# Leaving out the two idle products of each tick of the first step in an attention and feed-forward kernel

## What was changed

`WARM_PARTS` names the parts of a first-step tick in which one idle product is issued. It becomes empty, so these 32 products are no longer issued. The other 44, the scores, the turns and everything else stay as they are.

```diff
 WARM_FIRST = 14
 WARM_TURN = 12
-WARM_PARTS = (0, 2)
+WARM_PARTS = ()
```

## The computation

```python
x = x + xattn(layernorm(x), ctx, ctx)      # causal, 16 heads, softmax(q k^T * 32**-0.5) v
x = x + ffn(layernorm(x), w_gate, w_up, w_down)

def ffn(x, w_gate, w_up, w_down):
    gate = einsum('bsd,hd->bsh', x, w_gate)
    up = einsum('bsd,hd->bsh', x, w_up)
    return einsum('bsh,dh->bsd', silu(gate) * up, w_down)
```

## The kernel as it stood

| what | value |
| --- | --- |
| time, median of three runs | 1328.31 us (1323.55 to 1329.35) |
| the profiled execution: its own time, its span | 1325.08 us, 1323.3 us |
| granted TensorE clock, mean of the span | 0.995 |
| granted clock, 15 to 30, 30 to 45, 45 to 60 us | 0.89, 0.77, 1.00 |
| granted clock, 42 to 44 us | 1.00 |
| TensorE busy, 15 to 30, 30 to 45, 45 to 60 us | 11.16, 9.93, 12.65 us |
| VectorE busy in the same stretches | 11.47, 11.13, 10.21 us |
| TensorE busy share of the whole span | 97% |
| idle products (L788) in the trace | 71 products and 76 weight loads, starting between 2.1 and 59.5 us |

### Profiler output for the unedited kernel

How to read it: one execution, slowest core, us unless ns; L and a number is a source line. 1 busy time by engine, 2 the same in 40 slices (tenths; PEclk the granted TensorE clock), 3 DMA queues, 4 the chain that set the end, 5 groups by cost and what they waited for, 6 DMA issues and landing times.

```text
span 1323.3 us, 23546 instructions
## 1 busy us (share of the span) xinstructions
PE 1289.1 (97%) x7719; PEld 1070.4 (81%) x7724; DVE 869.8 (66%) x2462; ACT 575.2 (43%) x1218; POOL 426.2 (32%) x464
## 2 busy tenths in 40 slices
PE   6789999999999999999999999999999999999998
PEld 3589878888888888888888888888888888888898
DVE  6777767676676766776676766767667776653312
ACT  5445444553455425544445525554254443421111
POOL 7679722332223312333123222333122331211111
PEclk9899999999999999999999999999999999999999
DMA  9599879795896959887698957979499875942353
GB/s 356 174 327 301 265 224 221 171 223 144 200 222 162 211 154 233 187 193 176 182 210 182 210 142 200 219 171 206 155 226 200 190 185 160 185 112 98 134 193 131
DMA packets 270744, 259.28 MB, mean 196 GB/s; under 512 B 183072, under 2 KB 213280, under 8 KB 270624
## 3 DMA queue, kind: packets, MB, share of 16 engines
q1 hardware_dynamic: 247744, 236.13, 68.1%
q10 hardware_dynamic: 22880, 21.65, 7.0%
HBM read 149.42 MB, written 20.97 MB: 129 GB/s over the span
## 4 chain that ended last, share of the span: by engine, by line
PE 89%; DVE 2%; DMA 2%; POOL 1%; SPq 1%; issue 1%; ACT 0%; ACTq 0%; DVEq 0%; POOLq 0%
PE gate_ps L945 26%; PE up_ps L945 26%; PE down_ps L923 25%; PE pv_ps L871 5%; PE score_ps L841 4%; PE turn_ps L809 2%; DMA x_in<-x_dram 1%; DMA raw<-p_parts 1%; DMA raw<-gu_dram 1%; SPq L540 1%; PE pt_ps L852 1%; PE up_ps L923 0%; DVE x_pairs L1158 0%; POOL gu_lo L1411 0%; PE turn_ps L891 0%
## 5 line engine op out<-in xcount | busy, mean ns | idle before, releaser
L1402 POOL TENSOR_TENSOR h_lo<-h_full,h_hi 128x512 fp32r<-128x512 f32 (+1 forms) x128 | 156.8, 1225 | 530.9 <-ACT h_hi L1312 530.9
L1235 ACT ACTIVATE probs<-probs,neg_max 128x128 f32<-128x128 f32 x502 | 206.0, 450 | 214.2 <-DVE neg_max L1080 207.5
L1312 ACT ACTIVATE h_hi<-h_full 128x512 fp32r<-128x512 f32 (+1 forms) x144 | 84.2, 585 | 344.4 <-DVE h_full L1142 343.3
L945 PE MATMUL gate_ps<-yt_hi,gu_hi 128*128 128x512 f32 (+1 forms) x576 | 213.7, 371 | 4.6 <-DVE h_full L1134 4.6
L945 PE MATMUL gate_ps<-yt_lo,gu_hi 128*128 128x512 f32 (+1 forms) x576 | 212.6, 369 | 0.0
L945 PE MATMUL up_ps<-yt_hi,gu_hi 128*128 128x512 f32 (+1 forms) x576 | 212.0, 368 | 0.0
L945 PE MATMUL up_ps<-yt_lo,gu_hi 128*128 128x512 f32 (+1 forms) x576 | 211.9, 368 | 0.0
L945 PE MATMUL gate_ps<-yt_hi,gu_lo 128*128 128x512 f32 (+1 forms) x552 | 208.9, 378 | 0.0
L945 PE MATMUL up_ps<-yt_hi,gu_lo 128*128 128x512 f32 (+1 forms) x552 | 208.0, 377 | 0.0
L923 PE MATMUL down_ps<-dn_hi,h_lo 128*128 128x512 f32 x498 | 198.3, 399 | 0.0
L923 PE MATMUL down_ps<-dn_hi,h_hi 128*128 128x512 f32 x498 | 197.3, 396 | 0.7
(11 more groups left out here) (128 smaller groups left out, 1988.9 us busy)
## 6 DMA issues: line engine op xcount, KB each, us to landing
gu_lo<-gu_lo_dram SPq DMA_DIRECT2D x128, 512.0 KB, 4.6
dn_lo<-dn_lo_dram SPq DMA_DIRECT2D x64, 512.0 KB, 3.9
stacks<-split SPq DMA_DIRECT2D x342, 64.0 KB, 2.5
stacks<-split ACTq DMA_DIRECT2D x318, 64.0 KB, 3.2
out_dram<-x_pairs SPq DMA_DIRECT2D x32, 256.0 KB, 4.5
x_in<-x_dram SPq DMA_DIRECT2D x15, 512.0 KB, 3.8
ctx_in<-ctx_dram SPq DMA_DIRECT2D x15, 512.0 KB, 4.8
raw<-gu_dram SPq DMA_DIRECT2D x14, 512.0 KB, 7.1
```

What stands on the lines that cost most here:

```text
L945: mm = pe.matmul((gate_ps, up_ps)[u][:, columns(step)], gu_lo_of(i, a)[:, u, k] if term == 2 else gu_hi[:, a, u, k], (yt_lo if term == 1 e ...
L1235: act.activation(p, p, ACT.Exp, bias=neg_max[:, heads(i, t) % 3, tile:tile + 1], scale=-1.0).then_inc(exp_done, 1)
L1312: act.activation(h_hi[:, j % per, columns(step)], h_full[:, j % 2, columns(step)], ACT.Copy).then_inc(h_hi_done, 1)
L1402: pool.tensor_tensor(h_lo[:, j % per, columns(step)], h_full[:, j % 2, columns(step)], h_hi[:, j % per, columns(step)].bitcast(F32), ALU.s ...
```

## Timing with the edit

Change in run time: +0.32%.

The kernel takes 1329.10 us after the change and 1324.86 us before it, medians of 15 runs each: 4.2 us more, ratio 1.0032 with a 95% interval of 1.0022 to 1.0043.

What follows compares the result with a forecast made beforehand. The prediction took a loop of TensorE, ScalarE and VectorE to set the first step's pace. Lower clock cost up to 6.4 us, part hidden, and 1 us came off: +3 us, 1331 us, range 1325.5 to 1336.

Steps and rivals of the forecast that it cites:

- At full clock the products lie in slack: First step, plain ticks: TensorE waits for VectorE's split anyway, so leaving the 32 products out takes almost nothing off the loop.
- The clock falls in more of the first step: First step: without the products TensorE does less in every tick, so the lower clock, 0.50, was expected in more of it.
- The price: First-step ticks falling to the lower clock: 10 x 0.4 + 2 x 1.2 = 6.4 us if all fell, part hidden behind VectorE.
- About 1 us comes off in the group ticks: Ticks with group scores, TensorE back to back: some tenths of a microsecond per group saved, an estimated 1 us in all.
- A delay of the first step arrives at the end: First step's end is on the chain of waits and later steps are full of TensorE work, so delay should reach the end.
- The other side: First-step loop: without the products VectorE alone sets the pace at either clock; 1 to 2 us off, 1326.5 us; no chance given.

## Review

### Why the prediction was right, and which of its terms was off

The main cause: without the idle products TensorE does less in the ticks of the first step, the granted clock stands at 0.50 (1.2 GHz) for a good part of them, and the work that hides behind no wait gets slower, above all the scores and turns of a group of four heads. In the two traces it is 3.4 us more from the first head's turn to the first turn of the normalised rows (47.20 us before, 50.60 us after), and the kernel takes 4.2 us more (1324.86 to 1329.10 us). In the traces that turn comes 4.62 us later (61.24 to 65.86 us), but 1.2 us of it arise ahead of the first product that was left out. That it is the products' work and no other effect of their absence was shown by leaving them in place at 16 columns instead of 512: 5.2 us slower than before (1324.72 to 1329.93 us). That a late first step reaches the end was shown by adding 28 idle products at its end with the ticks untouched and the clock at 0.995: 4.6 us put in, 5.2 us measured. With the products doubled the clock held at 0.99 to 1.00 from 15 to 45 us, and the time was that of before (ratio 1.0000).

The forecast was a loss of 3 us, to 1331 us, where 4.2 us were lost; the direction was right and the size near. The 1328.31 us then known of before lie 3.5 us above its median of 15 runs, 1324.86 us; the base was too high and the loss too low, and in the 1331 us the two partly cancel, which is luck. Point by point:

- *At full clock the products lie in slack.* Right. A plain tick waits for VectorE's split of the head before, and without the products that wait grew from 9.0 to 13.8 us in total; the ticks got no shorter for it.
- *The clock falls in more of the first step.* Right: 0.89, 0.77 and 1.00 in the stretches from 15, 30 and 45 us on became 0.73, 0.73 and 0.67. From 0 to 15 us 1.00 became 0.85 too, but there the clock was at 0.50 already from 11 us on, ahead of the first product that was left out.
- *The price: ten plain ticks at 0.4 us and two group ticks at 1.2 us, 6.4 us at most, about half of it paid.* The total was near, but its terms were mis-sized, the plain ticks too high and the group ticks too low; that they make up for each other is luck, and the half was an estimate without a row. By the turns of the heads in the two traces, the 4.62 us are made of 1.2 us up to the first head (14.04 to 15.26 us), of 3.0 us in the four later group ticks, those in which TensorE has the scores of four heads to do (12.47 to 15.47 us in all), where the sum had 2.4, and of only 0.4 us in all 13 plain ticks together, where it had 4.0. The 1.2 us are no term that the sum forgot: up to there both kernels issue the same, and with the ticks of before and a delay added only at the end of the step the first head's turn came at 15.07 us. Before, three of the four group ticks, not two, had their scores at the full clock (about 0.28 us a product); after, none had (0.41 us). The one at 37.11 us before was at the lower clock already and lost nothing; the last, from 47.12 us before and 49.57 us after, alone lost 1.9 us. In some plain ticks the clock was as good as before or better, so that they gave back what the others lost.
- *About 1 us comes off in the group ticks.* Not to be seen, since they run at the lower clock. The doubled products, of which two more took such a tick from 2.77 to 2.98 us, put it at 0.2 us a tick, 0.8 us in four, near the estimate.
- *A delay of the first step arrives at the end.* Right, by the run with a delay alone (4.6 us put in, 5.2 us measured). The two profiled executions seemed to say otherwise, 4.62 us late at 61 us and 0.8 us at the end. They are one draw each: from the first turn of normalised rows to that of the next step took 98.6 us before and 95.1 us after, and in the runs with other products it took 95.6 us (doubled), 96.1 us (delay), 96.9 us (16 columns), 97.4 us (products kept only behind the group scores) and 98.4 us (kept only ahead of them), with no order by how late the first step was. Before had the longest of all, with a load of x of 8.72 us.
- *The other side: VectorE alone sets the pace at either clock, and 1 to 2 us come off.* It did not happen: in a group tick TensorE's work stands back to back, and half the clock goes into the time. For the plain ticks it was nearly so: 0.4 us more in 13 of them.

The Trainium skill's page "TensorE: Matmul & The Clock Gate", section "What's actually happening", says that the slow clock is the state TensorE is in by itself and that activity releases it. The traces here agree: 0.50 to 0.77 from 15 to 60 us with 16-column products, 0.99 to 1.00 with the full products doubled.

One more reading stays open. I had thought that the products just ahead of the group scores were the ones that count. With only these kept the kernel was 1.7 us slower than before, and with only the other half kept 1.6 us; their intervals overlap. Which product holds the clock up at which place was not settled, and the executions differ in it.

### What to carry to other kernels

An idle product in a gap of TensorE is free where the engine would have waited anyway. What the clock that it holds is worth shows where TensorE works without waits (here 3.0 us in four ticks, against 0.4 us in the other 13); judge it by the granted clock of that stretch and by the ticks that run back to back, not by the busy time that it adds. An effect of a few us at the start of a kernel is read at a fixed instruction where the stage ends, and its worth at the end from many runs, since a single pair of traces can differ by as much in a later stage. The stretch ahead of the first changed instruction is compared too: what differs there is not the change's.

### What the runs showed of the hardware

- The granted clock of one and the same kernel is not fixed. From 11 to 12.5 us, where TensorE has the scores and turns of the first group in all the kernels here, it was 1.00 in the profile of before, 0.90 with the delay added later, and 0.50 in the profile after the change. With the products kept only ahead of the group scores, the mean clock of an execution went from 0.985 to 0.995, and the time with it, from 1331.26 to 1325.01 us. Over the 99 executions whose clock is known, all kernels but the one with the added delay, time and mean clock go together with a correlation of -0.84, about 5.5 us for 0.01 of the mean clock. By that line the step from a mean of 0.994 (20 runs of before) to 0.9865 (15 runs after) is worth 4.1 us, near the 4.2 us measured; these runs are among the 99, so that is no independent check. With each set's own mean taken off the correlation is -0.76, at about 7 us for 0.01.
- An idle product that does not bring the clock up costs its own time at the lower clock where nothing waits: a group tick wholly at half the clock took 4.22 us with one idle product in it and 3.79 us with none.
